# Layer-0 attention as one flat loop over pairs of chunk and block; the list of index units written in the next stage

**Trace summary.** How to read it: one execution, slowest core, us unless ns; L and a number is a source line. 1 busy time by engine, 2 the same in 40 slices (tenths; PEclk the granted TensorE clock), 3 DMA queues, 4 the chain that set the end, 5 groups by cost and what they waited for, 6 DMA issues and landing times. The chain is left out here.

```text
span 5457.2 us, 86592 instructions
## 1 busy us (share of the span) xinstructions
PE 3932.0 (72%) x17861; PEld 2626.5 (48%) x17951; DVE 2287.5 (42%) x5853; ACT 1628.3 (30%) x4163; POOL 3434.5 (63%) x3577
## 2 busy tenths in 40 slices
PE   3466667667666666743899537999898987886867
PEld 2354555555555555532566414555555544453434
DVE  3455555666666666665222512333232322222211
ACT  1133444444444444443232501222121211120112
POOL 0277777777666666616222167777777777777774
PEclk8678888898988889865999778999999998897978
DMA  2244443333333333313322665555555555555553
GB/s 81 66 109 108 108 108 106 106 106 106 96 94 93 93 89 90 87 25 112 102 91 85 208 205 158 161 161 160 161 157 160 160 161 161 155 162 158 159 159 107
DMA packets 372892, 678.44 MB, mean 124 GB/s; under 512 B 157982, under 2 KB 225677, under 8 KB 372711
## 3 DMA queue, kind: packets, MB, share of 16 engines
q0 software_dynamic: 201152, 594.94, 39.0%
q1 hardware_dynamic: 136046, 50.25, 3.7%
q10 hardware_dynamic: 35641, 32.63, 1.9%
HBM read 616.23 MB, written 62.24 MB: 124 GB/s over the span
## 5 line engine op out<-in xcount | busy, mean ns | idle before, releaser
L1832 POOL DMA_INDIRECT sums_and_experts_rows<-rows_sums,sums_and_experts_idx x1760 | 1719.4, 977 | 590.1 <-issue 562.3
L567 POOL DMA_INDIRECT attend_bounded_rows<-rows_attention,attend_bounded_idx x1568 | 1483.7, 946 | 836.2 <-issue 608.6
L787 PE MATMUL attend_bounded_accp<-attend_bounded_msg,attend_bounded_oh 128*128 128x260 f32 x3904 | 1152.9, 460 | 346.5 <-DVE attend_bounded_msg L849 346.5
L787 PEld LDWEIGHTS attend_bounded_accp<-attend_bounded_msg,attend_bounded_oh 128*128 128x128 f32 x3904 | 887.8, 233 | 536.0 <-issue 363.4
L1881 PE MATMUL sums_and_experts_accp<-sums_and_experts_rows,sums_and_experts_oh 128*128 x1709 | 658.1, 423 | 341.3 <-SPq L1848 280.3
L2020 ACT ACTIVATE sums_and_experts_hid<-sums_and_experts_up,all_aff 128x512 f32<-128x512 f32 (+1 forms) x416 | 311.3, 752 | 1058.3 <-PE sums_and_experts_up L1922 563.3
L746 ACT ACTIVATE attend_bounded_msg<-attend_bounded_rows,attend_bounded_msg 128x64 f32<-128x64 f32 x1952 | 519.2, 337 | 287.6 <-DVE attend_bounded_msg L846 282.6
L1882 PE MATMUL sums_and_experts_accp<-sums_and_experts_rows,sums_and_experts_oh 128*128 x1752 | 525.3, 300 | 75.0 <-SPq L1848 72.9
L1881 PEld LDWEIGHTS sums_and_experts_accp<-sums_and_experts_rows,sums_and_experts_oh 128*128 x1752 | 183.6, 105 | 704.1 <-issue 572.5
L849 DVE TENSOR_TENSOR attend_bounded_msg<-attend_bounded_rows,attend_bounded_weight 128x768 f32<-128x768 f32 x488 | 465.4, 954 | 16.9
L741 ACT ACTIVATE attend_bounded_oht<-attend_bounded_tp 128x512 bf16<-128x512 bf16 x488 | 280.7, 594 | 613.6 <-PE attend_bounded_tp L769 608.1
(11 more groups left out here) (261 smaller groups left out, 3890.8 us busy)
## 6 DMA issues: line engine op xcount, KB each, us to landing
sums_and_experts_rows<-rows_sums,sums_and_experts_idx POOLq DMA_INDIRECT x1760, 3.1
attend_bounded_rows<-rows_attention,attend_bounded_idx POOLq DMA_INDIRECT x1568
experts_gelu_rows<-slot_rows SPq DMA_DIRECT2D x28, 516.0 KB, 3.8
collect_y<-results POOLq DMA_DIRECT2D x14, 896.0 KB, 7.3
rows_sums<-collect_thirds SPq DMA_DIRECT2D x7, 1344.0 KB, 5.2
src_runs<-src_units SPq DMA_DIRECT2D x438, 2.0 KB
sums_and_experts_own<-turned_rows ACTq DMA_DIRECT2D x53, 128.0 KB, 2.9
rows_attention<-project_rows SPq DMA_DIRECT2D x7, 910.0 KB, 4.2
```

Of the source, the lines that this page charges most:

```text
L567: pool.indirect_dma_start(rows[u][:, k, :], None, tab, bass.IndirectOffsetOnAxis(ap=idx[u][:, k:k + 1], axis=0)).then_inc(gathered[u][k * ...
L787: last = pe.matmul(accp[:, 0:H * A], oh[u % 2][h][:, k, :], msg[h][:, k, :, :].rearrange("p h a -> p (h a)"), start=(h == 0 and k == 0), s ...
L1832: pool.indirect_dma_start(rows[k][:, u, :], None, tab, bass.IndirectOffsetOnAxis(ap=idx[:, u, k:k + 1], axis=0)).then_inc(gathered[u], 16)
```

**Timings so far.**

- median of 3 runs: 5461.42 us (5456.31 to 5464.3)
- the profiled execution: 5458.94 us, span 5457.2 us
- PE busy: 3932.0 us (72%)
- POOL (GpSimd) busy: 3434.5 us (63%)
- DVE (VectorE) busy: 2287.5 us (42%)
- POOL, gathers of the attention (L567): 1568 instructions, mean 946 ns
- PE, sums of the attention (L787): 3904 instructions, mean 460 ns
- POOL's wait at the block's end before the combination: 58.0 us

**Reference program.**

```python
x = x + _L0_gnn_ref(_layernorm(x), src, dst, ...)      # attention over edges
x = x + _L0_ffn_ref(_layernorm(x), ...)                # 8 experts, top 2
x = x + _L1_gnn_ref(_layernorm(x), W, M, src, dst)     # sum of messages over the same edges
x = x + _L1_ffn_ref(_layernorm(x), ...)
# _L0_gnn_ref:
e = leaky_relu((s_src + p_src)[src] + (s_dst + p_dst)[dst], 0.2)
ex = exp(e - segment_max(e, dst)[dst])
a = ex / segment_sum(ex, dst)[dst]
out = segment_sum(ft[src] * a[:, :, None], dst)
```

**Change tried.** The engines no longer loop over blocks inside chunks: each goes once over all pairs, two pairs in a round, and buffers that belonged to a chunk now belong to the pair's parity (one-hots, offsets, scores, a second PSUM bank for the sum, the messages of the first half). TensorE turns the next pair's one-hots and spreads its factors between the matmuls of the present sum. Each of VectorE and ScalarE steps to the next pair with register arithmetic (`Pair.step`). The indices are loaded by SyncE with DMAs, and SyncE hears of gathered rows and frees the buffers. The listing of src_runs moves, unaltered, from SyncE's part of the attention to SyncE's part of the combination, ahead of the stores of `pad`. Five small VectorE instructions in the stage before count the pairs.

```diff
 def attend_bounded(...)
         @block.sync
-            def list_block(b):
-                lo, hi = load_run(sp, c, b)
-                with sp.Fori(lo, hi) as e:
-                    sp.dma_start(src_runs[...], src_units[ds(e, 1), :]).then_inc(run_st, 16)
-                    sp.reg_add(r, r, 1)
-            ...
-            sp.wait_ge(run_st, after((sp.snap(r) + 1) * 16))
+                for u in range(NR):
+                    load(u, u)                       # idx[u] <- c.src_all, by DMA
+                sp.sem_inc(rows_free, NR - 1)
+                with sp.Fori(0, z.NB // NR) as i:
+                    for u in range(NR):
+                        sc = NR * i + u
+                        sp.wait_ge(gathered[u], (i + 1) * 16 * K)
+                        sp.sem_inc(rows_in, 1)
+                        load(sc + NR, u)
+                        sp.wait_ge(msg_ready, after(sp.snap(r) * 2))
+                        sp.wait_ge(last_msg_ready, after(sp.snap(r) * 2))
+                        sp.sem_inc(rows_free, 1)
+                        ...                          # r += width of the span
         @block.tensor
+                def main(t, p, ahead):
+                    pe.wait_ge(acc_added, after(t + 1))
+                    for k in range(HK):
+                        last = add(t, p, 0, k)
+                    last.then_inc(main_done, 1)
+                    if ahead:
+                        turn(t + 1, 1 - p)
+                    for k in range(HK // 2):
+                        add(t, p, 1, k)
+                    if ahead:
+                        spread_factors(t + 1, 1 - p)
+                    for k in range(HK // 2, HK):
+                        last = add(t, p, 1, k)
+                    last.then_inc(main_done, 1)
         @block.vector
+                def move(p):
+                    dve.reg_mov(buf, at.chunk() & (NR - 1))
+                    dve.reg_mov(done[1], done[0])
+                    dve.reg_mov(done[0], at.b)
+                    at.step()                        # two loads of the span, register arithmetic
+                    offsets(p)
+                def one(t, p):
+                    match(t, p)                      # one-hots of pair t
+                    weigh_rows(t - 1, 1 - p, 1)
+                    take(t, p)                       # sum of pair t - 2 into c.acc
+                    move(1 - p)
+                    dve.wait_ge(ab_ready, after(t + 1))
+                    weigh_rows(t, p, 0)
 def combine(...)
         @block.sync
             sp.wait_ge(w_in, after(16 * NW))
+            def list_block(b):
+                lo, hi = load_run(sp, c, b)
+                with sp.Fori(lo, hi) as e:
+                    sp.dma_start(src_runs[...], src_units[ds(e, 1), :]).then_inc(run_st, 16)
+                    sp.reg_add(r, r, 1)
+            ...
             sp.wait_ge(pad_ready, after(1))
             sp.wait_ge(counted, after(1))
             with sp.Fori(0, X) as e:
                 ...                                  # 8 stores of pad to slot_rows
             sp.wait_ge(padded, after(16 * X))
+            sp.wait_ge(run_st, after((sp.snap(r) + 1) * 16))
```

More of the change, by code:

```diff
@@ L212, in _ @@
             pool.memset(c.src_all[:, NB * K:(NB + z.NR) * K], 0)
+            pool.memset(c.dst_all[:, NB * K:(NB + 2) * K], float(T * P + 1))
+            pool.memset(c.spans[0:1, 2 * NB:].rearrange("o (s c) -> o s c", c=2)[:, :, 0], 0)
+            pool.memset(c.spans[0:1, 2 * NB:].rearrange("o (s c) -> o s c", c=2)[:, :, 1], 1)
             pool.memset(c.ident[:, :], 0.0)
@@ L272, in _ @@
             sp.wait_ge(span_moved, after(16 * NT))
-            sp.dma_start(c.spans[0:1, :], c.span_d.rearrange("(o s) c -> o (s c)", o=1)).then_inc(span_moved, 16)
+            sp.dma_start(c.spans[0:1, 0:2 * NB], c.span_d.rearrange("(o s) c -> o (s c)", o=1)).then_inc(span_moved, 16)
             sp.wait_ge(units_st, after(16 * NT))
@@ L593, in bound_scores @@
         wide_f = c.sb(ctx, "wide_f", [1, 1])
+        span_f = c.sb(ctx, "span_f", [1, z.NB, 2])
+        many = c.sb(ctx, "many", [1, z.NB])
+        total = c.sb(ctx, "total", [1, 1])
         tp = c.ps(ctx, "tp", [P, P])
@@ L621, in _ @@
             ch = Chain(dve, dve_step)
+            ch.link(dve.tensor_copy(span_f[:, :, :], c.spans[0:1, 0:2 * z.NB].rearrange("o (s c) -> o s c", c=2)))
+            ch.link(dve.tensor_tensor(many[:, :], span_f[:, :, 1], span_f[:, :, 0], ALU.subtract))
+            ch.link(dve.tensor_reduce(total[:, :], many[:, :], AX.X, ALU.add))
+            ch.link(dve.tensor_scalar(c.couples[:, :], total[:, :], -1.0, None, ALU.add))
+            ch.link(dve.tensor_scalar(c.couples[:, :], c.couples[:, :], 1, None, ALU.arith_shift_right))
             dve.wait_ge(s_in, after(16))
@@ L655, in bound_scores, with __init__, chunk, block @@
                  + [(sem, 1) for sem in (ends_ready, both_ready, pq_z, pq_ready)])
-def attend_bounded(c, tab, src_units, src_runs):
+class Pair:
+    def __init__(self, eng, c):
+        self.eng, self.c = eng, c
+        name = lambda n: eng.alloc_register(f"{c.phase}_{n}")
+        self.sc, self.b, self.hi, self.last = name("chunk"), name("block"), name("block_end"), name("last")
+        lo, hi = load_span(eng, c, 0)
+        eng.reg_mov(self.sc, 0)
+        eng.reg_mov(self.b, lo)
+        eng.reg_mov(self.hi, hi)
+    def chunk(self):
+        return self.eng.snap(self.sc, min_val=0, max_val=self.c.z.NB + 1)
+    def block(self):
+        return self.eng.snap(self.b, min_val=0, max_val=self.c.z.T - 1)
+    def step(self):
+        eng, shift = self.eng, self.c.z.T.bit_length()
+        lo, hi = load_span(eng, self.c, self.chunk() + 1)
+        eng.reg_mov(self.last, ((eng.snap(self.b) + ((1 << shift) + 1) - eng.snap(self.hi)) >> shift) & 1)
+        last = eng.snap(self.last)
+        eng.reg_mov(self.b, (eng.snap(self.b) + 1) * (1 - last) + lo * last)
+        eng.reg_mov(self.hi, eng.snap(self.hi) * (1 - last) + hi * last)
+        eng.reg_add(self.sc, self.sc, self.last)
+def couples_of(eng, c):
+    return eng.value_load(c.couples[0:1, 0:1], min_val=c.z.NB // 2 - 1, max_val=c.z.NB * c.z.T // 2)
+def attend_bounded(c, tab):
     nc, z = c.nc, c.z
@@ L666, in attend_bounded @@
     KV = HK - 1
+    assert NR & (NR - 1) == 0 and z.NB // 2 >= 2
     with ExitStack() as ctx:
         s = lambda n: c.sem(ctx, n)
-        rows = [c.sb(ctx, f"rows{u}", [P, K, D + H]) for u in range(NR)]
+        rows = c.sb(ctx, "rows", [P, NR, K, D + H])
         idx = [c.sb(ctx, f"idx{u}", [P, K], I32) for u in range(NR)]
-        ab = [c.sb(ctx, f"ab{u}", [P, K, 2, H]) for u in range(NR)]
-        dl = [c.sb(ctx, f"dl{u}", [P, K]) for u in range(2)]
-        oh = [[c.sb(ctx, f"oh{u}{h}", [P, HK, P]) for h in range(2)] for u in range(2)]
+        ab = [c.sb(ctx, f"ab{p}", [P, 1, K, 2, H]) for p in range(2)]
+        fb = [c.sb(ctx, f"fb{p}", [P, 1, 3, 2 * H], BF16) for p in range(2)]
+        dl = [c.sb(ctx, f"dl{p}", [P, K]) for p in range(2)]
+        oh = [[c.sb(ctx, f"oh{p}{h}", [P, HK, P]) for h in range(2)] for p in range(2)]
         oht = [c.sb(ctx, f"oht{h}", [P, HK * P], BF16) for h in range(2)]
         pair = [c.sb(ctx, f"pair{h}", [P, HK, 2, H]) for h in range(2)]
-        msg = [c.sb(ctx, f"msg{h}", [P, HK, H, A]) for h in range(2)]
+        first = [c.sb(ctx, f"msg{p}", [P, HK, H, A]) for p in range(2)]
+        second = c.sb(ctx, "msg_second", [P, HK, H, A])
+        msg = [[first[p], second] for p in range(2)]
         tp = [c.ps(ctx, f"tp{h}", [P, HK * P], BF16) for h in range(2)]
@@ L679, in attend_bounded @@
         factor = [c.sb(ctx, f"factor{h}", [P, HK, 2 * H]) for h in range(2)]
-        accp = c.ps(ctx, "accp", [P, 512])
+        accp = [c.ps(ctx, f"accp{p}", [P, 512]) for p in range(2)]
         nodes = c.ps(ctx, "nodes", [P, P])
         weight = c.ps(ctx, "weight", [P, 2, HK, H])
[L683 to L688, removed]
+        gathered = c.gathered
+        names = ("rows_free", "rows_in", "ab_ready", "dve_step", "onehot_ready", "turned", "oht_ready", "fe_ready",
+                 "w_ready", "msg_ready", "last_msg_ready", "main_done", "acc_added", "final_step", "cleared")
+        (rows_free, rows_in, ab_ready, dve_step, onehot_ready, turned, oht_ready, fe_ready,
+         w_ready, msg_ready, last_msg_ready, main_done, acc_added, final_step, cleared) = (s(n) for n in names)
+        idx_in = [s(f"idx_in{u}") for u in range(NR)]
         block = c.block(ctx)
@@ L692, in _, with load @@
         def _(sp):
-            r = sp.alloc_register(f"{c.phase}_entries")
-            sp.reg_mov(r, 0)
-            def list_block(b):
-                lo, hi = load_run(sp, c, b)
-                with sp.Fori(lo, hi) as e:
-                    sp.dma_start(src_runs[ds(sp.snap(r, min_val=0, max_val=T * z.NE - 1), 1), :],
-                                 src_units[ds(e, 1), :]).then_inc(run_st, 16)
-                    sp.reg_add(r, r, 1)
[L703 to L709, removed]
```

(205 more changed lines are left out.)

47 lines of the change are left out of this document (removed).

**After the run.** Slower: a run takes 4.6% more time than it did.

The changed kernel takes 5709.85 us (median of 4 runs, 5705.98 to 5710.91) against 5462.73 us for the kernel before: a ratio of 1.0457, with a 95% interval of 1.0444 to 1.0469. It is slower by about 247 us.

What follows compares the result with a forecast made beforehand. Gathers were to bound the attention and SyncE's listing the combination: 5461 - 135 (attention gain) + 358 (longer combination) = 5684 us, 8 times in 10 between 5640 and 5740 us; slower with chance 0.93.

Steps and rivals of the forecast that it cites:

- The combination would grow by 358 us, to some 565 us: Combination: SyncE first lists 438 entries for 540 us, then stores pads; some 565 us, 358 us more than before.
- The combination ends when SyncE is through: Combination, 207 us before: SyncE's finish sets its end, and nothing in the other engines' work fills the listing time.
- 8 us for the pads to land: End of the combination: about 8 us for stored pads to land, besides 13.4 us between first and last start.
- strongest case for a faster kernel: Listing: an entry costs only 0.52 us without gathers, 228 us in all; kernel near 5355 us; chance of faster 0.05.
- The attention would gain 135 us, at most 150, because the gathers become the floor: Attention: 1568 gathers at 1.25 us end at 2195 us; combination starts near 2235 us, not 2386.6 us.
- 15 us for hitches: Attention: allowance for hitches, by which the counted gain is 135 us and not the at most 150 us.
- The new pair would take 6.5 to 7 us, bounded by VectorE: Attention: VectorE's own instructions and register steps bound a pair at 6.5 to 7 us, so gathers set the pace.
- the register step: Attention, VectorE: the 2.27 us at a new chunk leaves VectorE's path in part.
- Turning and spreading amid the sum would take TensorE off the path of a pair: Attention, TensorE: turning and spreading go into the sum; no separate size given, within a pair of 6.5 to 7 us.

**Why the prediction was right, and where its terms were off.**

The kernel became slower because SyncE's listing of src_runs, a job of more than half a millisecond that lay hidden under a 2.1 ms attention, was put into a stage that had only 207 us of other work and cannot end before SyncE is through. The number that shows it: in the kernel before, with this move alone and nothing else changed, the time went from 5464 to 5831 us; and with the flat loop kept but the listing put back under the attention, it fell from 5710 to 5365 us. The move costs 367 us with the old loops and 345 us with the flat one; the flat loop with the listing still under the attention gains 99 us.

The prediction of 5684 us was 26 us low, and not by terms that made up for each other: the gain was put 15 us too high and the cost 17 us too low, both to the same side, and the later stages gave back 4 us, which together is the 26 us to within 2.

- *The combination would grow by 358 us, to some 565 us.* It grew by 375 us, to 582 us. The mechanism was right and the size 17 us short: 438 entries took 557 us and not 539 us. Most entries take the same 1.07 us in both kernels, and the steps from one block to the next take 5 us more in all. Some 11 of the 17 us lie in about 50 entries that take mostly 1.28 us, with the other engines busy as well as silent. All but one of them stand in every fourth block of the list, whose loop is the last of four copies in the code; there the gaps between the same instructions are longer. With the listing alone moved and the old loops kept, these blocks had the usual pace, and all 438 entries took 546 us. Why that one copy is slower was not tried.
- *The combination ends when SyncE is through.* This holds for the kernel after. In the kernel before, SyncE's last pad had landed by 2575 us, GpSimd scattered until 2583 us, and the next stage began at 2594 us; SyncE had waited for the other engines for 166 us ahead of its stores and for 18 us at the end. The slip changed little, because the prediction added up the new stage from SyncE's own work and did not add 540 us to the old one. Its 8 us for the pads to land stood on no row that it named; the longest landing in the kernel before took 7.1 us, and in the kernel after the next stage began 4.7 us after the last pad was issued.
- *The pace of an entry does not depend on the gathers.* The prediction's strongest case for a faster kernel was the opposite, that an entry falls to the 0.52 us of its DMA instruction once the gathers are silent. It does not: with every compute engine idle and the DMA engines busy for 2% of the time, entries still come 1.07 us apart. Copying 4 KB in place of 2 KB left the instruction at 0.53 us, so the transfer does not set the pace either. The Trainium skill, "DMA: Bandwidth & Descriptors", section "Issuing engines are not separate DMA queues", says that the time to initiate a DMA is usually small relative to the DMA itself. This loop of 2 KB copies differs: with the DMA engines at 2%, the issuing engine's 1.07 us set the price of each.
- *The attention would gain 135 us, at most 150, because the gathers become the floor.* It gained 120 us. The gathers do set the pace: 160 in 200 us up to 2000 us, where the kernel before had fallen to 138 between 1600 and 1800 us. GpSimd's pauses between the 1568 gathers, counted as what lies above the usual 1.25 us from start to start, sank from 133 us to 14 us in all, which is nearly the whole gain. The last gather was done at 2214 us, 4 us later than the prediction allowed with its 15 us for hitches (2195 + 15): besides the pauses, the first was issued at 240.3 and not at 234.4 us, since SyncE's index loads start only at 235 us. The rest of what is missing is the end: from the last gather to the combination it took 53 us and not 40.
- *The new pair would take 6.5 to 7 us, bounded by VectorE.* It is bounded by VectorE, but takes 7.3 to 7.4 us. The term mis-sized is the register step: the 2.27 us at a new chunk were to leave VectorE's path in part, and they are now 2.0 us of idle VectorE at every pair. This mattered little, since a chunk's gathers take 10 us anyway. Where it shows is most likely after 2000 us: all but 0.2 us of GpSimd's pauses fall there, while VectorE works pair after pair and hardly waits for another engine. No run had a shorter step.
- *Turning and spreading amid the sum would take TensorE off the path of a pair.* This is what carries the gain: with the turning put after the sum in an otherwise equal flat loop, VectorE waited 1.1 us a pair for the factors, the pair took 8.5 us, and the kernel was 163 us slower. The prediction had not said how much hung on it.

**What to carry to other kernels.**

Before a hidden job is moved, compare its own length with the time for which the engine that runs it waits in the new stage: 540 us do not fit into 184 us of waits, and the 120 us that the other stage gained do not make up for the rest. A loop of small DMAs is priced by the start-to-start time of its entries in the trace, not by the duration of the DMA instruction or by its bytes. When one engine is needed for bookkeeping, its background job can often be cut into shares between the bookkeeping steps: here that kept a gain of 99 us that the move had turned into a loss of 247 us.

**What the runs showed of the hardware.**

- SyncE takes 1.07 us for one entry of a loop whose DMA instruction shows as 0.52 us; more register work in the loop (a unit number to compute, a count to raise) made it 1.49 us, and going to the next block, with two loads of bounds and a new loop, took 2.4 to 2.8 us from entry to entry in the kernel before and 2.4 to 3.0 us in the kernel after.
- The same loop of one DMA and five short instructions took 1.07 us an entry in four of its copies in the code and mostly 1.28 us in another, in the same run; the difference lies in gaps between the instructions.
- A step of VectorE's registers to the next pair, two loads from SBUF of 0.30 us each and the arithmetic on them, leaves VectorE idle for 2.0 us, longer than any single instruction of the pair (0.95 us for 128x768).
